# Norm stages of a two-layer MoE kernel with no arithmetic on GpSimd

## The diff under test

No arithmetic of the norm stages is left on GpSimd. The high halves of the weights are written by DMAs that cast to fp16, issued by GpSimd once `x` is loaded (layer 0) or finished (layer 1). The low halves are subtracted on VectorE, one of 16 pieces per batch of the attention. The mean and variance are joined from the two halves that `bn_stats` gives, the root is taken on ScalarE as exp(-0.5 ln v) with one Newton step, for the next pair ahead of time. The low half of the normalised rows is subtracted on VectorE; in layer 1 the high half is rounded on ScalarE and all of the sum is done on VectorE. The layer-0 results come back in eight loads of their own into the space of the old weights, and ScalarE takes all eight SiLUs first. The fills of the sorted rows in HBM are issued earlier.

```diff
@@ SyncE
-            sp_.wait_ge(s_const, 2)
             fill_rows(0)
-            fill_rows(1)
...
+            load_b2(0)
+            def load_pieces(l):
+                for n in range(2 * E):
+                    past(sp_, L[l]["w_lo"], n - 1)
+                    load_piece(l, n, n % 2)
+                    if l == 0 and n == 1:
+                        fill_rows(1)
+            load_pieces(0)
...
             experts(0)
+            for u in range(NU):
+                load_y(0, u, y_all[u], y_in(0, u)[0])
+            load_b2(1)
+            load_pieces(1)
             experts(1)
@@ GpSimd
-                        g.tensor_tensor(hl[:, :, 1, :], xnf[:, p, :, :], hl[:, :, 0, :], ALU.subtract).then_inc(
-                            S["lo"], 1)
-                    weights_low(l, 2 * j, 0)
...
+            def weights_high(l, w1, w2):
+                for e in range(E):
+                    g.dma_start(w1_16[:, e, 0, :], w1[e]).then_inc(L[l]["w_hi"], 16)
+                    g.dma_start(w2_16[:, e, 0, :, :], w2[e].rearrange("(c p) d -> p c d", p=P)).then_inc(
+                        L[l]["w_hi"], 16)
...
+            for u in range(NU):
+                pool.wait_ge(s_x[u], 16)
+            weights_high(0, ew1, ew2)
+            scatter(0)
+            experts(0)
+            pool.wait_ge(L[1]["added"], NU)
+            weights_high(1, fw1, fw2)
+            scatter(1)
+            experts(1)
@@ ScalarE, norm stage
+                def inv_std(j):
+                    r = nw_y[:, j % 2, :]
...
+                    a.activation(r, nw_v[:], ACT.Ln, scale=1.0 / D).then_inc(S["r0"], 1)
...
+                    a.activation(r, r, ACT.Exp, scale=-0.5).then_inc(S["r0"], 1)
...
+                    a.activation(nw_w[:], r, ACT.Square).then_inc(S["r0"], 1)
...
+                    if l == 1:
+                        act.wait_ge(S["xn"], KU * (u + 1))
+                        a.activation(unit_hl(u)[:, :, 0, :], xnf[:, p, :, :], ACT.Copy).then_inc(S["hi"], 1)
...
-                    if l == 1 and j < NJ - 1:
-                        experts_high(j)
...
                 if l == 1:
-                    for p in range(2):
-                        silu_of(p, 0, p)
+                    for u in range(NU):
+                        silu_of(u)
+                    nc.scalar.preload_act_table_set("natural_log_exp_and_others")
+                inv_std(0)
@@ VectorE
+            def weights_low(l, e, w, slot, uses):
...
+                v.tensor_tensor(t[:, :, 1, :], w_in[:, slot:slot + 1, :], t[:, :, 0, :], ALU.subtract).then_inc(
+                    L[l]["w_lo"], 1)
...
+                def finished_x(u):
...
+                    v.tensor_tensor(y, y, unit_att(0, u), ALU.mult).then_inc(S["times_att"], 1)
...
+                    v.tensor_tensor(x, x, y, ALU.add).then_inc(S["added"], 1)
...
+                def variance(j):
...
+                    v.tensor_tensor(between, of[:, :, 1], of[:, :, 4], ALU.subtract).then_inc(S["norm_step"], 1)
+                    v.tensor_tensor(within_halves, of[:, :, 2], of[:, :, 5], ALU.add).then_inc(S["norm_step"], 1)
+                    v.tensor_tensor(nw_a[:], of[:, :, 1], of[:, :, 4], ALU.add).then_inc(S["norm_step"], 1)
...
+                def halves(u, p):
...
+                    v.tensor_tensor(hl[:, :, 1, :], xnf[:, p, :, :], hl[:, :, 0, :], ALU.subtract).then_inc(S["lo"], 1)
...
                 def body(j):
...
-                        for k in range(KU):
-                            step(v.bn_aggr(mv[:, p, k, :], stats[:, p, k, :]), wait=p and k == KU - 1)
...
-                    for _ in range(NEWTON):
...
+                    if within(j + 1, NJ):
+                        for p in range(2):
+                            statistics(2 * j + 2 + p)
+                        variance(j + 1)
...
+                    halves(2 * j, 0)
+                    if within(j + 1, NJ):
+                        rstd(j + 1)
+                    halves(2 * j + 1, 1)
@@ VectorE, attention 0
+                        if q == 1:
+                            weights_low(0, j, p, p, j + 1)
...
+                dve.wait_ge(L[0]["w_hi"], 16 * 2 * E)
                 in_pairs(dve, NB, body)
@@ VectorE, linear attention
+                        if i == 1 and within(b, NB):
+                            weights_low(1, j, p, p, j + 1)
...
+                dve.wait_ge(L[1]["w_hi"], 16 * 2 * E)
```

More of the change, by code:

```diff
@@ L13 @@
 U32 = mybir.dt.uint32
-RSQRT_SEED = 0x5F3759DF
-NEWTON = 3
 def past(engine, sem, value):
@@ L161, in build @@
         y_sb = prob[:, :, 0:2 * D].rearrange("p s (t d) -> p s t d", t=2)
[L162 to L168, removed]
+        y_rows = [t[:, :, :, :].rearrange("p e h n -> p (e h n)").bitcast(F32).rearrange(
+            "p (b k d) -> p b k d", k=KU, d=D) for t in (w1_16, w2_16[:].rearrange("p e h c d -> p e h (c d)"))]
+        y_all = [y_rows[u // 4][:, u % 4] for u in range(NU)]
         LOADS = [(0,), (1,), (2,), (3,), (4,), tuple(range(5, NU))]
         GATED = (1, 3, 5)
-        scratch = [work[:, :, :].rearrange("p a n -> p (a n)"),
-                   h16[:, :, :, :, :].rearrange("p a b c n -> p (a b c n)").bitcast(F32)]
+        w_in = h16[:, :, :, :, :].rearrange("p a b c n -> p (a b c n)").bitcast(F32).rearrange("p (s n) -> p s n", n=FF)
+        scratch = start_f32
         PER = SLOTS // P
-        REPEAT = min(n for n in range(1, PER + 1) if PER % n == 0 and PER // n * ROW // 2 <= 2 * C * TS)
-        pad_rows = h16[:, :, :, :, :].rearrange("p a b c n -> p (a b c n)").bitcast(I32)[
-            :, 0:PER // REPEAT * ROW // 2].rearrange("p (r n) -> p r n", n=ROW // 2)
+        PADS = (6, 3)
+        pad_rows = slots[:, 0:2, :].rearrange("p s n -> p (s n)").bitcast(I32)[:, 0:PADS[0] * ROW // 2].rearrange(
+            "p (r n) -> p r n", n=ROW // 2)
         bank = ctx.enter_context(nc.psum_tensor("bank", [P, 8, 512], F32))
@@ L190, in build @@
         s_b2 = sem("s_b2")
-        s_x = [sem(f"s_x{p}") for p in range(2)]
+        s_x = [sem(f"s_x{u}") for u in range(NU)]
         s_prep = sem("s_prep")
@@ L210, in build @@
                                             "qts", "out", "att"]}
-        FIN = {n: sem(f"fin_{n}") for n in [f"y_in{n}" for n in range(len(LOADS))] + ["gated", "silu", "times_att", "added"]}
+        Y_IN = [sem(f"y_in{n}") for n in range(len(LOADS))]
+        FIN = {n: sem(f"fin_{n}") for n in ["gated", "silu", "times_att", "added"]}
         def xnt(l, b):
@@ L279, in _, with load_piece, load_b2 @@
         def _(sp_):
[L280 to L293, removed]
+            def load_piece(l, n, slot):
+                w1, w2 = ((ew1, ew2), (fw1, fw2))[l]
+                if n % 2:
+                    dst, src = w_in[:, slot, :].rearrange("p (c d) -> p c d", c=C), w2[n // 2].rearrange("(c p) d -> p c d", p=P)
+                else:
+                    dst, src = w_in[:, slot, :], w1[n // 2]
+                sp_.dma_start(dst, src).then_inc(L[l][f"w_in{slot}"], 16)
             def fill_rows(l):
-                n = PER // REPEAT * ROW // 2
+                n = PADS[l] * ROW // 2
                 sp_.dma_start(rows_d[l].bitcast(I32).rearrange("(p a r) d -> p a (r d)", p=P, a=1).rearrange(
                     "p a (c n) -> p (a c) n", n=n),
[L300 to L304, removed]
+                    pad_rows[:, 0:PADS[l], :].rearrange("p (o r) n -> p o (r n)", o=1).to_broadcast(
+                        [P, PER // PADS[l], n])).then_inc(s_zeroed[l], 16)
+            def load_b2(l):
+                sp_.dma_start(b2[:, :, :].rearrange("p e d -> p (e d)"),
+                              (eb2, fb2)[l].rearrange("(o e) d -> o (e d)", o=1).to_broadcast([P, E * D])).then_inc(s_b2, 16)
+            sp_.dma_start(unit(x_sb, 0), unit_rows(x_d, 0)).then_inc(s_x[0], 16)
             for i, w in enumerate((wq_d, wk_d, wv_d)):
@@ L313, in _ @@
                     s_small, 16)
[L314 to L319, removed]
-                for p in range(2):
[L321 to L325, removed]
+            for u in range(1, NU):
+                sp_.dma_start(unit(x_sb, u), unit_rows(x_d, u)).then_inc(s_x[u], 16)
             sp_.wait_ge(s_const, 2)
             fill_rows(0)
-            fill_rows(1)
-            for l, b in enumerate((eb2, fb2)):
-                sp_.dma_start(b2[:, l, :, :].rearrange("p e d -> p (e d)"),
-                              b.rearrange("(o e) d -> o (e d)", o=1).to_broadcast([P, E * D])).then_inc(s_b2, 16)
+            load_b2(0)
[6 more added lines that the diff above has]
+            load_pieces(0)
             def experts(l):
@@ L531, in body @@
                 def body(j):
-                    if l == 1 and within(j + 1, NJ):
-                        for p in range(2):
-                            silu_of(2 * j + 2 + p, j + 1, p)
                     for p in range(2):
@@ L541, in body @@
                             to_sbuf(2 * j - 2 + p, p)
-                    if l == 1 and j < NJ - 1:
-                        experts_high(j)
-                def experts_high(j):
```

(138 more changed lines are left out.)

140 lines of the change are left out of this document (28 added, 112 removed).

## The computation

```python
xn = layernorm(x)
s = softmax_attention(xn, Wq, Wk, Wv)
e = max(top_k(xn @ gate_w + gate_b, 2).indices)          # one expert of 8 per token
x = x + s * silu(2 * (gelu(xn @ w1[e] + b1[e]) @ w2[e] + b2[e]))

xn = layernorm(x)                                         # mean and variance over 128
s = linear_attention(xn, W_qkv)                           # 16 heads, softplus features
p = softmax(xn @ router_W + router_b); e = argmax(p)
x = x + s * silu(p[e] * (relu(xn @ W1[e] + b1[e]) @ W2[e] + b2[e]))
```

## Where the time went without the edit

| what | value |
|---|---|
| time, median of 3 runs | 744.13 us (743.54 to 745.54) |
| profiled execution: time, span | 747.74 us, 746.0 us |
| busy in the span: TensorE, VectorE, ScalarE, GpSimd | 67%, 76%, 67%, 51% |
| chain that ended last: TensorE, VectorE, ScalarE, issue | 34%, 32%, 12%, 9% |

### One profiled run, no edit

How to read it: one execution, slowest core, us unless ns; L and a number is a source line. 1 busy time by engine, 2 the same in 40 slices (tenths; PEclk the granted TensorE clock), 3 DMA queues, 4 the chain that set the end, 5 groups by cost and what they waited for, 6 DMA issues and landing times.

```text
span 746.0 us, 18280 instructions
## 1 busy us (share of the span) xinstructions
PE 502.4 (67%) x5427; PEld 411.5 (55%) x5428; DVE 568.4 (76%) x1347; ACT 498.4 (67%) x1123; POOL 379.4 (51%) x358
## 2 busy tenths in 40 slices
PE   1134479999998989899202345577777988989800
PEld 0124257777786878798201232355555877878700
DVE  7999788878885757677399996788887765657638
ACT  4365158888888757577355756599998765757534
POOL 3666127777000756667436652577750465657610
PEclk9756589999999989999755555699999998999955
DMA  9428901111200443433253110011111343433279
GB/s 245 117 58 327 334 17 56 53 51 53 50 0 9 71 76 79 83 68 79 68 166 112 57 58 0 32 54 51 53 53 28 46 74 63 83 70 86 50 189 261
DMA packets 120313, 64.88 MB, mean 87 GB/s; under 512 B 70490, under 2 KB 112288, under 8 KB 120256
## 3 DMA queue, kind: packets, MB, share of 16 engines
q1 hardware_dynamic: 111168, 47.28, 25.4%
q0 software_dynamic: 9088, 16.88, 7.8%
HBM read 22.54 MB, written 33.18 MB: 75 GB/s over the span
## 4 chain that ended last, share of the span: by engine, by line
PE 34%; DVE 32%; ACT 12%; issue 9%; DMA 6%; POOL 4%; DVEq 1%; ACTq 1%; POOLq 0%; SPq 0%
PE bank L1167 10%; PE bank L1168 10%; PE bank L1169 9%; POOL experts_y L492 4%; DMA experts_y<-prob,ids 4%; PE bank L1254 3%; DVE stats L783 3%; ACT pt L681 2%; DVE w L264 2%; DVE h L1090 2%; DVE ss L1011 2%; DVE x_sb L769 1%; DVE nw_a L821 1%; DVE work L765 1%; ACT h L688 1%
## 5 line engine op out<-in xcount | busy, mean ns | idle before, releaser
L492 POOL DMA_INDIRECT experts_y<-prob,ids x156 | 165.8, 1063 | 171.4 <-DVE prob L1096 127.0
L681 ACT ACTIVATE pt<-bank,b 128x256 f32<-128x256 f32 x312 | 122.8, 474 | 73.9 <-PE bank L1169 52.5
L481 POOL DMA_INDIRECT sorted_rows<-xn,pos x128 | 122.9, 960 | 84.5 <-DVE pos L942 46.1
L1167 PE MATMUL bank<-w,h 128*128 x624 | 121.6, 222 | 8.3 <-DVE h L1090 8.3
L1169 PE MATMUL bank<-w,h 128*128 x624 | 119.7, 222 | 0.0
L1168 PE MATMUL bank<-w,h 128*128 x624 | 119.5, 222 | 0.1
L1167 PE MATMUL bank<-xgt,w 128*128 128x256 f16 x312 | 87.4, 280 | 14.5 <-issue 10.8
L1168 PE MATMUL bank<-xgt,w 128*128 128x256 f16 x312 | 87.3, 280 | 0.0
L1169 PE MATMUL bank<-xgt,w 128*128 128x256 f16 x312 | 87.3, 280 | 0.0
L522 ACT ACTIVATE tv<-x_sb,shift,nw_y 128x128 f32<-128x128 f32 x112 | 43.9, 479 | 56.4 <-DVE shift L825 56.4
L1167 PEld LDWEIGHTS bank<-w,h 128*128 128x128 f16 x624 | 61.8, 99 | 17.4 <-issue 15.2
(11 more groups left out here) (212 smaller groups left out, 1596.7 us busy)
## 6 DMA issues: line engine op xcount, KB each, us to landing
sorted_rows<-h SPq DMA_DIRECT2D x2, 5031.0 KB, 25.1
h<-experts_y SPq DMA_DIRECT2D x10, 512.0 KB, 5.1
x_sb<-in_L_attn_x SPq DMA_DIRECT2D x8, 512.0 KB, 5.4
w_in<-in_L_ffn_w SPq DMA_DIRECT2D x16, 256.0 KB, 3.3
w_in<-in_L_ffn_W SPq DMA_DIRECT2D x16, 256.0 KB, 3.2
out<-x_sb SPq DMA_DIRECT2D x16, 256.0 KB, 3.3
experts_y<-prob,ids POOLq DMA_INDIRECT x156, 2.4
sorted_rows<-xn,pos POOLq DMA_INDIRECT x128, 2.3
```

Of the source, the lines that this page charges most:

```text
L481: g.indirect_dma_start(rows_d[l][:, :], bass.IndirectOffsetOnAxis(pos[:, t:t + 1], 0), xn16[:, t, :], None).then_inc(L[l][f"scat{t % 4}"], 16)
L492: g.indirect_dma_start(y_d[l][:, :], bass.IndirectOffsetOnAxis(ids[:, r, t:t + 1], 0), y_sb[:, s % 2, t, :], None, bounds_check=NT * P - 1 ...
L681: a.activation(h32[:, g, c * TS:c * TS + TS], bank[:, 2 + 2 * (r % 2) + g, c * TS:c * TS + TS], ACT.Gelu if l == 0 else ACT.Relu, bias=b1[ ...
L1167: pe.matmul(out, left(0), right(0), start=start, stop=False)
```

## Timing with the edit

New time over old: 0.9706, so faster.

The changed kernel takes 723.25 us (median of four runs, 719.42 to 726.24) against 743.94 us before: a ratio of 0.9706, 95% interval 0.9658 to 0.9754. Its profiled execution took 724.05 us with a span of 722.3 us; the one of before was 747.74 us, 3.8 us above its median, so the two traces differ by 23.7 us where the medians differ by 20.7.

What follows compares the result with a forecast made beforehand. Both norm stages were taken as bound by VectorE, attention 0 by TensorE. The terms summed as 744 - 14 - 12 + 1 + 5 = 724 us, with a range of 712 to 737 us.

Steps and rivals of the forecast that it cites:

- 14 us off norm stage 0: Norm stage 0: the gain taken after VectorE loses 35 us and gains 10, with ScalarE as the next limit.
- 12 us off norm stage 1: Norm stage 1: VectorE falls by about 15 us, but the eight SiLUs run first, so 12 us is taken.
- 1 us more for attention 0: Attention 0: bound by TensorE, busy 99.8 of 100 us; sixteen added subtractions of about 0.7 us cost 1 us.
- 5 us more for the linear attention: Linear attention: 11 us more of subtractions brings VectorE from 83% to about 95%, ScalarE at 93%; cost 5 us.
- 35 us gone and 10 added: Norm stage 0, VectorE: weight casts and most small steps leave, 35 us; eight low halves add 10 us in all.
- The slow cast: Float32 cast on VectorE, 1817 ns against 1218 for a product called of like size, read as held up beside GpSimd.
- The estimate of 11 us a pair of units: Norm stage 0: ScalarE's estimated time per pair, making it the next limit close behind VectorE.
- the eight SiLUs hold the first root of stage 1: Norm stage 1: the SiLUs run first and delay the first root, so 12 us is taken from about 15.
- some 25 us until VectorE waits for them: Casting DMAs of the weights: they have some 25 us before VectorE waits for them.
- the way to a slower end: Late layer 1 casting DMAs: VectorE waits about 20 us before each attention, linear attention becomes VectorE's; about 752 us; slower 0.04.

## Looking back

### Why the prediction was right

**The size and the stages.** Forecast were 724 us, with 14 us off norm stage 0, 12 us off norm stage 1, 1 us more for attention 0 and 5 us more for the linear attention. Measured were 723.25 us and, between the traces, 16.2 and 11.2 us off, 0.1 and 1.9 us more; the expert stages and the final sum added 1.7 us that were not forecast.

**The main cause.** In the kernel before, arithmetic on GpSimd held VectorE up in both norm stages, and the change took that arithmetic away. With GpSimd's operations cut to one column in the kernel before, and all of VectorE's casts, steps and sums left in place, the time was 705.68 us against 741.32 us for the kernel before measured alongside; norm stage 0 fell from 91.5 to 74.9 us, as far as by the whole change (75.3), and norm stage 1 from 89.4 to 67.9 us, further than by the change (78.2). The same cast of weights took 1817 ns beside GpSimd and 418 without, a step of 128 x 16 elements 476 and 175 ns. The same instructions kept VectorE busy for 79.4 us in norm stage 0 before and for 58.3 us without that arithmetic beside them, in norm stage 1 for 80.8 and 54.1 us. So 21.1 and 26.6 us of its busy time were the hold; the whole change took off 28.2 and 24.2 us. The other way round, with the split of layer 0's weights put back into norm stage 0 of the changed kernel, 16 casts of 6.0 us in all raised VectorE's busy time by 14.7 us, the stage was 8.6 us longer and the time 729.3 us (ratio to before 0.9816, the change itself 0.9706). How far the stages were shortened by the hold alone stays open, since the run with one column also leaves out GpSimd's own durations and four sums of `x`. Taking the statistics and the root a pair ahead, also part of the change, was put back by no run; norm stage 0 reached 74.9 us without it.

**What was weighed wrongly.** The prediction named the hold, but booked VectorE's fall as work taken off it. In norm stage 0 that was 35 us gone and 10 added, of which it took 14 since ScalarE would be the next limit; in norm stage 1 it was 15 us, of which it took 12. VectorE's busy time fell by 28.2 and 24.2 us, and mostly because operations were no longer held: undisturbed, the 16 casts are 6.7 us and the nine operations of the three Newton steps 1.6 us a pair. The slow cast was set beside a product of twice its size; the fair comparison, the other eight casts of its own shape, took 421 ns in the same trace. With the root put back on VectorE the changed kernel took 716.04 us (ratio to before 0.9643, interval 0.9603 to 0.9683; the change itself 0.9706, 0.9658 to 0.9754): moving the root to ScalarE brought nothing. Putting the rows' low halves back on GpSimd, which takes 9.8 us a stage off VectorE, cost time: 732.99 us (ratio 0.9876).

The term of norm stage 1 came out by luck. VectorE's busy time fell by 9 us more than forecast, and its idle time grew by 13.0 us where the forecast allowed 3 for the wait on the SiLUs; the two errors nearly cancel, 11.2 us against 12. In norm stage 0 the held durations left with the operations, whatever the reason, and the limit that the prediction set on the gain, ScalarE, was the right one.

**ScalarE as the next limit.** That ScalarE would come close behind was right: in the changed kernel it is busy 41.0 of 43 us in norm stage 0 and VectorE 31.2. The estimate of 11 us a pair of units fits a pair without table loads. In the changed kernel a pair in mid-stage took 13.0 us (25.25 to 38.24), with two loads of 1.28 us for the logarithm and the exponential; with one table that holds both, loaded ahead, it took 10.3 us (23.23 to 33.52), the kernel 714.46 us (ratio 0.9642) and norm stage 0 68.1 us, 7.2 us less. The gain of the change stopped at 16 us there because of those loads.

**The SiLUs first.** Forecast was that the eight SiLUs hold the first root of stage 1. In the changed kernel VectorE sits idle for 8.2 us until 372.85 us for it, where the forecast took off 3. With the root on VectorE the stage was 4.6 us shorter, 73.6 us; the linear attention behind it gave 2.2 us of that back.

**The subtractions of weights in the attentions.** Their 11 us each were forecast to cost 1 and 5 us; the stages grew by 0.1 and 1.9 us. The linear attention's term was mis-sized: VectorE's load rose to 80.8 of 90 us beside ScalarE's 82.4, and most of the subtractions fitted into VectorE's idle time. No run takes only them out. The two kernels without them have linear attentions of 109.2 and 109.4 us (the kernel before, with GpSimd's arithmetic and without), the five with them 111.3 to 113.5 us. In attention 0 the 1 us was about right: without the subtractions it took 135.8 us in the changed kernel, with them 136.9.

**The casting DMAs.** Forecast were some 25 us until VectorE waits for them, and the way to a slower end was a wait of about 20 us; its 752 us are not worked out (20 us before each of two attentions on top of 724 would be 764). In layer 1 they were issued from 406 to 416.5 us and landed 4.8 us after issue (median), so by about 421 us; VectorE needed them at about 427.6 us and its idle time just before ended with TensorE's logits. From the first issue to the need were 21.5 us, near the forecast, and some 6 us of them were left over. In layer 0 the median landing took 24.2 us, from issues at 21.3 to 32 us, and VectorE's waits up to attention 0 name no DMA of weights.

The Trainium skill, page "SBUF — State Buffer", section "SBUF: two separate sides", describes an exclusive lock between VectorE and GpSimd for operations with two inputs in SBUF or in a two-port mode, held for a whole instruction. The traces agree: VectorE's casts and sums grew by 0.8 to 2.0 us beside GpSimd operations of 1.2 to 3.3 us, and `bn_stats`, with one input, kept a mean of 270 to 279 ns in both norm stages of every kernel. In the kernel before, small steps that take 175 ns alone ended within 0.05 us of the GpSimd operation beside them (start, us, engine, line):

```profile
24.48 1.15 POOL L437 TENSOR_TENSOR w<-w_in,w 128x512 f16<-128x512 f32 x1
25.59 1.15 POOL L440 TENSOR_TENSOR w<-w_in,w 128x512 f16<-128x512 f32 x1
24.58 1.08 DVE L821 TENSOR_TENSOR nw_a<-nw_y 128x16 f32<-128x16 f32 x1
25.70 1.08 DVE L822 SCALAR_TENSOR_TENSOR nw_a<-nw_a,nw_v 128x16 f32<-128x16 f32 x1
```

### What to carry to other kernels

Before moving work off a busy engine, compare the same operation's duration in a quiet stretch: if a 128 x 512 cast takes 1.8 us here and 0.42 us there, the engine is held, and the thing to move is the other engine's work. Doing 1.2 us of subtraction on the busy engine itself was cheaper than 2.2 us of it on GpSimd beside it. When a function goes to ScalarE, look for table loads in the trace of each layer: here one set loaded ahead served layer 1, and layer 0, without it, had eight loads.

### What was not expected of the hardware

- A step of only 128 x 16 elements is held too: 880 ns in the mean with GpSimd's subtractions in the stage, 175 without.
- Logarithm and exponential, in one table when it is asked for, caused two loads of 1283 ns for every pair of units when it was not.
- Eight low halves cost VectorE 9.8 us a stage and still shortened the stages against GpSimd's doing them, by 2.4 and 6.8 us.
